# Causal mask of self-attention: from mask matmuls on the scores to a zeroing of the exponentials

**Profile.** How to read it: one execution, slowest core, us unless ns; L and a number is a source line. 1 busy time by engine, 2 the same in 40 slices (tenths; PEclk the granted TensorE clock), 3 DMA queues, 4 the chain that set the end, 5 groups by cost and what they waited for, 6 DMA issues and landing times. The chain is left out here.

```text
span 1609.2 us, 23346 instructions
## 1 busy us (share of the span) xinstructions
PE 1231.3 (77%) x7412; PEld 710.3 (44%) x7442; DVE 1103.1 (69%) x2072; ACT 872.1 (54%) x1426; POOL 928.5 (58%) x963
## 2 busy tenths in 40 slices
PE   4689889989987398999863677269999999456542
PEld 2234433444432254566562576135555555234421
DVE  1699999989989336888815366456776766258772
ACT  3786687687684023444411466126666666346663
POOL 1688989989878302443415355286666661136664
PEclk9799999999999779999965899679999999755565
DMA  4131231231230300000064300100000000100000
GB/s 130 69 105 41 79 112 47 78 112 47 72 106 7 80 0 15 21 22 28 14 145 179 91 24 26 45 11 11 15 15 15 15 9 8 34 20 19 16 14 20
DMA packets 70442, 77.19 MB, mean 48 GB/s; under 512 B 9376, under 2 KB 59232, under 8 KB 69824
## 3 DMA queue, kind: packets, MB, share of 16 engines
q1 hardware_dynamic: 66880, 69.23, 14.3%
q0 software_dynamic: 2304, 4.79, 0.8%
q10 hardware_dynamic: 1152, 1.85, 0.3%
HBM read 59.71 MB, written 16.14 MB: 47 GB/s over the span
## 5 line engine op out<-in xcount | busy, mean ns | idle before, releaser
L656 POOL TENSOR_TENSOR mb_g<-mb_h,mb_crep 128x1024 f32<-128x1024 f32 x128 | 300.3, 2357 | 61.7 <-DVE mb_h L587 53.0
L587 DVE TENSOR_TENSOR_SCAN mb_h<-mb_dA,mb_dBx 128x1024 f32<-128x1024 f32 x128 | 291.4, 2276 | 9.4 <-issue 8.6
L350 PE MATMUL mb_yps<-mb_g,mb_ident 128*128 128x512 f32 x512 | 252.3, 617 | 28.3 <-POOL mb_g L656 28.2
L580 DVE TENSOR_TENSOR mb_dBx<-mb_du,mb_dBx 128x1024 f32<-128x1024 f32 x128 | 154.8, 1210 | 39.8 <-POOL mb_du L688 32.6
L460 ACT ACTIVATE mb_dA<-mb_dl,mb_a_neg 128x510 f32<-128x510 f32 x256 | 166.4, 710 | 24.1 <-DVE mb_h L587 23.8
L1933 DVE TENSOR_REDUCE sa_mx<-sa_mps 128x3 f32<-128x384 f32 x256 | 130.5, 551 | 54.7 <-PE sa_mps L1743 52.5
L1860 ACT ACTIVATE sa_p<-sa_sps 128x384 f32<-128x384 f32 x256 | 112.2, 493 | 95.5 <-PE sa_sps L1759 93.8
L350 PEld LDWEIGHTS mb_yps<-mb_g,mb_ident 128*128 128x128 f32 x512 | 97.6, 194 | 123.5 <-issue 69.5
L990 POOL TENSOR_TENSOR xa_e<-xa_e,xa_rc 128x1024 f32<-128x1024 f32 x32 | 60.2, 1902 | 113.6 <-DVE xa_rc L965 113.6
L337 PE MATMUL mb_dBx<-mb_bc,mb_sel 128*128 128x512 bf16 x234 | 73.7, 391 | 15.9 <-DVE mb_h L587 14.7
L2589 POOL TENSOR_SCALAR tl_hq<-tl_hr 128x512 bf16<-128x512 f32 x32 | 61.5, 1921 | 18.2 <-ACT tl_hr L2358 16.2
(11 more groups left out here) (369 smaller groups left out, 3024.5 us busy)
## 6 DMA issues: line engine op xcount, KB each, us to landing
mb_crep<-mb_c_rows SPq DMA_DIRECT2D x64, 512.0 KB, 4.0
ff_w<-ff_w_w SPq DMA_DIRECT2D x2, 2048.0 KB, 12.9
x_sorted<-ff_xs SPq DMA_DIRECT2D x1, 2640.0 KB, 17.9
ff_xs<-x_sorted SPq DMA_DIRECT2D x10, 264.0 KB, 5.3
mb_xt<-x SPq DMA_DIRECT2D x8, 256.0 KB, 4.2
x<-mb_xo SPq DMA_DIRECT2D x8, 256.0 KB, 2.3
xa_xt<-x SPq DMA_DIRECT2D x16, 128.0 KB, 2.1
x<-xa_xo SPq DMA_DIRECT2D x16, 128.0 KB, 1.8
```

The costliest lines, as they stand in the source:

```text
L350: m = pe.matmul(yps[:], ident[:], g[S % R][:, e, :], start=False, stop=(i == Q - 1 and e == 1))
L580: V.tensor_tensor(dBx[S % RP][:], du[j][:].unsqueeze(1).broadcast_to([P, 2, N]), dBx[S % RP][:], ALU.mult).then_inc(dBx_done, 1)
L587: V.tensor_tensor_scan(h[S % R][:].rearrange("p e n -> p (e n)"), dA[S % R][:].rearrange("p e b t -> p (e b t)"), dBx[S % RP][:].rearrange ...
L656: G.tensor_tensor(g[S % R][:], h[S % R][:], crep[:, 2 * i:2 * i + 2, :], ALU.mult).then_inc(g_done, 1)
```

**Starting point.**

| what | before |
|---|---|
| time, median of 3 runs | 1613.86 us (1608.05 to 1614.35) |
| the profiled execution's own time | 1611.13 us |
| its span | 1609.2 us |
| busy over the span: PE, DVE, ACT, POOL | 77%, 69%, 54%, 58% |
| score matmuls of self-attention, first to last start | 1081.0 to 1381.2 us |
| matmul groups of the score mask | 256 (two in each pair), 256 columns each |
| exponentials | 256 of 128x384, 494 ns each between 1140 and 1300 us |

**Task.**

```python
q, k = apply_rope(q, cos, sin), apply_rope(k, cos, sin)
scores = einsum('bhqd,bhkd->bhqk', q, k) / sqrt(8)
scores = where(tril(ones((T, T))), scores, -inf)
out = einsum('bhqk,bhkd->bhqd', softmax(scores), v)
x = layernorm(x + out @ Wo.T + bo)
```

**Patch.** The score-mask matmuls are gone, and the two score matmuls of a head are complete by themselves. VectorE takes each quad's exponentials in columns 128 to 383, caps them at 3e38 (a masked score can be large, and its exponential infinite) and multiplies them with a tile of ones and zeros, in place (`keep`). The value matmuls wait for it rather than for the exponentials, are placed one step later (odd c instead of even), as are the copies of their results, and `p` has three buffers instead of two. The mask on the scores for the maxima stays.

```diff
-    MR, XR, XBR, VR, KR = 3, 3, 6, 5, 3
+    MR, XR, XBR, VR, KR, PR = 3, 3, 6, 5, 3, 3
+    BIG = 3e38
...
-        p = [s.sb(f"p{k}", [P, 4, 384]) for k in range(2)]
+        p = [s.sb(f"p{k}", [P, 4, 384]) for k in range(PR)]
...
+        def quad_of(i, c):
+
+            return (i - 1, c // 2 - 2) if c >= 4 else (i - 2, c // 2 + 2)
...
                     pe.matmul(sps[hh][:, 0:T], kT[u % KR][rows[hh], a, P:T], qmT[u % 2][rows[hh], a, :],
-                              start=True, stop=False)
+                              start=True, stop=True)
                 for hh in range(2):
-                    pe.matmul(sps[hh][:, T:3 * P], kT[u % KR][rows[hh], a, 0:P], qmT[u % 2][rows[hh], a, 0:P],
-                              start=False, stop=False)
-                for hh in range(2):
-                    m = pe.matmul(sps[hh][:, P:3 * P], identb[:], mask_k[:], start=False, stop=True)
+                    m = pe.matmul(sps[hh][:, T:3 * P], kT[u % KR][rows[hh], a, 0:P], qmT[u % 2][rows[hh], a, 0:P],
+                                  start=True, stop=True)
                 m.then_inc(S_mm, 1)
...
-                pe.wait_ge(exp_done, NH * u + 4 * q + 4)
+                pe.wait_ge(kept, QUADS * u + q + 1)
...
-                if c % 2 == 0:
-                    uv, q = (i - 1, c // 2 - 2) if c >= 4 else (i - 2, c // 2 + 2)
+                if c % 2 == 1:
+                    uv, q = quad_of(i, c - 1)
                     if on(uv):
                         values(uv, q)
...
-                ahead(sc, val_mm, QUADS * u + q - 1)
-                A(p[q % 2][:, h % 4, :], sps[h % 2][:, 0:3 * P], ACT.Exp).then_inc(exp_done, 1)
+                ahead(sc, val_mm, QUADS * u + q - PR + 1)
+                A(p[(QUADS * u + q) % PR][:, h % 4, :], sps[h % 2][:, 0:3 * P], ACT.Exp).then_inc(exp_done, 1)
...
-                if c == 6 and on(i - 1):
+                if c == 7 and on(i - 1):
                     take_values(i - 1, 0)
-                if c == 2 and on(i - 2):
+                if c == 3 and on(i - 2):
                     take_values(i - 2, 1)
...
+            def keep(u, q):
+                dve.wait_ge(exp_done, NH * u + 4 * q + 4)
+                diagonal = p[(QUADS * u + q) % PR][:, :, P:3 * P]
+                V.scalar_tensor_tensor(diagonal, diagonal, BIG, keep_k[:].unsqueeze(1).broadcast_to([P, 4, 2 * P]),
+                                       ALU.min, ALU.mult).then_inc(kept, 1)
...
                 if on(i):
-                    top_of(i, 2 * c), top_of(i, 2 * c + 1)
+                    top_of(i, 2 * c)
+                if c % 2 == 0 and on(quad_of(i, c)[0]):
+                    keep(*quad_of(i, c))
+                if on(i):
+                    top_of(i, 2 * c + 1)
```

More of the change, by code:

```diff
@@ L1609, in attn_stage @@
         mask_q = s.sb("mask_q", [P, 2, P], BF16)
-        mask_k = s.sb("mask_k", [P, 2, P], BF16)
+        keep_k = s.sb("keep_k", [P, 2 * P])
         wqkv = s.sb("wqkv", [P, 3 * D])
@@ L1660, in attn_stage @@
         r_done, stat_own, var_done, std_own = s.sem("r_done"), s.sem("stat_own"), s.sem("var_done"), s.sem("std_own")
-        shift_done, xo_done = s.sem("shift_done"), s.sem("xo_done")
+        shift_done, xo_done, kept = s.sem("shift_done"), s.sem("xo_done"), s.sem("kept")
         block = s.block()
         loads = [(ident, w["ident"]), (wqkv, w["wqkv"]), (bqkv, w["bqkv"]), (rcos, w["rcos"]), (rsin, w["rsin"]),
-                 (identb, w["identb"]), (mask_q, w["mask_q"]), (mask_k, w["mask_k"]), (woT, w["woT"]), (bo, w["bo"])]
+                 (identb, w["identb"]), (mask_q, w["mask_q"]), (keep_k, w["keep_k"]), (woT, w["woT"]), (bo, w["bo"])]
         LOADED = 16 * len(loads)
@@ L1766, in values @@
                 pe.wait_ge(v_done, u + 1)
-                pe.wait_ge(exp_done, NH * u + 4 * q + 4)
+                pe.wait_ge(kept, QUADS * u + q + 1)
                 for j in range(4):
-                    pe.matmul(ops[VS * j:VS * j + VS, q % 2, :], vs[u % VR][:, 0, 4 * q + j, :], p[q % 2][:, j, 0:T],
+                    pe.matmul(ops[VS * j:VS * j + VS, q % 2, :], vs[u % VR][:, 0, 4 * q + j, :], p[(QUADS * u + q) % PR][:, j, 0:T],
                               start=True, stop=False)
@@ L1772, in values @@
                     m = pe.matmul(ops[VS * j:VS * j + VS, q % 2, 0:P], vs[u % VR][:, 1, 4 * q + j, :],
-                                  p[q % 2][:, j, T:3 * P], start=False, stop=True)
+                                  p[(QUADS * u + q) % PR][:, j, T:3 * P], start=False, stop=True)
                 m.then_inc(val_mm, 1)
@@ L2703, in attn_layout @@
         "identb": bf16_bits(np.eye(P)),
-        "mask_q": np.stack([mask, mask], 1), "mask_k": np.stack([mask.T, mask.T], 1),
+        "mask_q": np.stack([mask, mask], 1), "keep_k": np.tile(np.triu(np.ones((P, P), np.float32)), (1, 2)),
         "wqkv": np.concatenate([p["WQ_w"].T, p["WK_w"].T, p["WV_w"].T], 1),
```

**Outcome.** New time over old: 1.0224, so slower.

The change makes the kernel slower. The median is 1648.82 us (1642.3 to 1652.86, 4 runs) against 1613.08 us before (1608.05 to 1614.35, 4 runs), a ratio of 1.0224 with a 95% interval of 1.0183 to 1.0264, or about 36 us. The forecast was 1606 us, in a range from 1593 to 1619 us.

A forecast was written before the change was run, and what follows sets the result against it. The prediction took TensorE as the limit before and VectorE after: 1614 us, less 10 us from the new floor, plus 5 us for waits left, less 3 us at the stage's drain, gave 1606 us, range 1593 to 1619 us.

The forecast's parts named there:

- TensorE sets the pace: Self-attention stage before the change: TensorE busy for 235 of 240 us from 1100 to 1340 us, at full granted clock.
- the score mask costs it about 0.27 us a pair: TensorE in self-attention: removing two 256-column mask matmuls per pair saves 0.27 us, 35 us over 128 pairs.
- VectorE would become the limit: Self-attention, same 240 us of work: VectorE grows by 64 to 232 us, TensorE falls by 28 to 208 us.
- The step that failed: VectorE in self-attention: 64 new in-order operations of 128x1024 f32 at 1.25 us each, 80 us in the stage.
- A second term: VectorE in self-attention: waits for TensorE's maxima largely vanish, but with three maxima banks 5 us is charged for those left.
- the small gain that was forecast: Whole kernel: 1606 us against 1614 us before; faster by over 0.5% given a chance of 0.46.
- The slow case named in the forecast: Operation of 1.35 us or more between the maxima holds their banks: near 1623 us; chance of over 0.5% slower 0.17.

**Why the prediction was wrong.**

**What holds.** The forecast said that TensorE sets the pace, that the score mask costs it about 0.27 us a pair, and that VectorE would become the limit. In the trace before, TensorE was busy for 235 of 240 us, and with the later value matmuls and the third buffer, but the mask left on TensorE, the kernel took 1611.1 us against 1611.1 us for the kernel before. Where a mask had taken 0.32 us ahead of the value matmuls, these now follow at once. After the change VectorE is the fullest engine, with 213 us of 240 against TensorE's 200.

**The step that failed** is the cost of the new operation on VectorE: 1.25 us for each zeroing and nothing for its neighbours, so that VectorE grows to 232 us of 240 and the stage still gains. It was taken from VectorE's rows alone and took no account of GpSimd, which was busy for 159 of the same 240 us in the same memory. The nearest row of that size, 1.22 us, gave the undisturbed length well (1217 ns at the median), but not the disturbed one: it had one input in PSUM, while the zeroing has both in SBUF.

**A second term was too small**, too: the 5 us charged for waits that are left. With a maximum of the same columns in the zeroing's place, a pass of 1.21 us that nothing stretched, VectorE was still idle for 19 us of 240, and the kernel took 1616.6 us instead of the forecast 1606 us.

**The main cause** of the 36 us is that VectorE's zeroing and GpSimd's operations hold each other up. The zeroing takes 1193 ns at best, 1363 ns in the mean and up to 1733 ns. Two of GpSimd's three casts of 128x512 take 1485 and 1600 ns at the median, where they took 609 and 610 ns before. GpSimd's splits of the keys now fall on the small operations by which VectorE negates the maxima, and three of these, 216 to 241 ns long at the median before, take 450 to 692 ns. Two of these three, which multiply the maxima by -1, read a single tensor from SBUF, so two inputs aren't needed for such a hold. Why the splits fall there was not taken apart: with the zeroing cut to 8 columns the casts were back at 612 ns, yet the first of the three still took 485 ns.

Two runs show it from both sides. With a maximum of the same 1024 columns instead of the zeroing (1209 ns, one input from SBUF, almost no output) the kernel took 1616.6 us, and all these durations went back, though VectorE was then busier, 221 instead of 213 us of 240. With the zeroing whole but GpSimd's work on queries, keys and values cut to a quarter or less, the changed kernel took 1591.3 us, against 1601.7 us for the kernel before with the same cut. So writing the whole output isn't what costs the time. The two runs don't take away the same: the maximum removes the collision and is worth 32 us, but leaves the kernel 5 us above the one before. The cut also shortens GpSimd's own work, on which ScalarE waited 14.1 us of 240 with the maximum and 0.9 us with the cut. With the pass in place, the small gain that was forecast came only with both gone.

The Trainium skill, page "SBUF — State Buffer", section "Who interferes with whom", states that a VectorE instruction with two SBUF inputs contends with a GpSimd instruction that reads SBUF. The same page of the Trainium skill, section "SBUF: two separate sides", states that whichever of the two starts first keeps the shared ports for its whole length. The trace agrees: a zeroing that began 0.02 us behind a GpSimd subtraction took 1.73 instead of 1.21 us, and the GpSimd cast begun during it took 1.49 instead of 0.61 us. The first of these sections of the Trainium skill has `tensor_reduce` never contend on this chip; the maximum, with the casts beside it at 612 ns, agrees too.

**How it becomes 36 us.** Against the run with the maximum, the zeroing costs VectorE 87.2 instead of 77.4 us in the stage, and the six small operations of the negation 35.9 instead of 24.2 us. That is 21.5 us in VectorE's own line. The other 11 us of the 32 between these two kernels are not divided further; the trace shows three things behind them. TensorE waits longer for the maxima (19.2 instead of 10.9 us of 240) and for ScalarE's copies of the results (12.6 instead of 8.5 us). Those copies stand behind a normalisation on ScalarE that waits for GpSimd (19.2 instead of 14.1 us). And TensorE's own pace suffers: the mean granted clock of the stretch is 0.95 instead of 0.99, and TensorE is busy for 277.7 instead of 268.7 us with the same matmuls of the 128 pairs. In this line of the timeline after (start us, us, and idle before), TensorE has been idle for 1.79 us, waiting for VectorE's maxima. Its score matmuls then take 0.40 us a group instead of 0.28, and the granted clock from 1204.1 to 1206.0 us is 0.50, the lower of its two levels (1.2 GHz):

```profile
1204.11 0.40 PE L1742 MATMUL sa_mps<-sa_kT,sa_qT 64*128 64x256 bf16 x2 [1.79 <-DVE sa_mx L1936]
```

**The rivals.** The order of the work costs nothing by itself (1611.1 us). The zeroing standing between two maxima isn't the main cause either: behind both, the kernel took 1657.9 us. VectorE's plain time is the smaller part. With the zeroing cut to 8 columns the kernel took 1596.6 us, with the maximum 1616.6 us and with the zeroing 1648.8 us: about 20 us for a pass of that length, and 32 us more for the zeroing. Of the 5 us that the maximum leaves over the kernel before only the place is seen, the waits for maxima and copied results; no run took them apart.

**The slow case named in the forecast**, a zeroing of 1.35 us or more ending near 1623 us, came true in its condition (1.36 us in the mean) but not its price. It priced half a microsecond a sequence on the maxima banks. The contention also lengthened what the change didn't touch, on both engines, and the pairs of a sequence took 337.8 / 16 = 21.1 us instead of 18.8 us.

**The hint was in the trace before.** One of the small operations of the negation had a median of 216 ns but a maximum of 493 ns:

```profile
L1949 DVE TENSOR_TENSOR sa_mx<-sa_mx,sa_qs x16: 215/216/493, 1074.5 to 1365.1; 128x32 f32<-128x32 f32 x16
```

The one long execution is that of the first sequence, at 1074.5 us, when GpSimd was at its casts of the keys; the other 15 took 0.21 to 0.22 us, and with GpSimd's work cut the maximum was 218 ns. So before the change it hardly mattered, because the negation and GpSimd's splits fell together for the first sequence alone. A plainer sign stood in the cross-attention of the same trace, in an operation of 2 columns with one input:

```profile
L142 DVE TENSOR_SCALAR xa_mv<-xa_mv x16: 169/1056/1262, 635.3 to 813.9; 128x2 f32<-128x2 f32 x16
```

The one that began at 708.08 us took 0.99 us and ended 0.02 us after a GpSimd multiplication that had started before it.

**What to carry to other kernels.**

Before moving work to VectorE, count which inputs come from SBUF, and look at what GpSimd does at that time: with 64 passes of 1.2 us and two SBUF inputs, beside a GpSimd that was two thirds busy, the kernel ended 36 us later here, and with one-input maxima of the same length 5 us later. One input is no safeguard for every operation: small one-input operations were held here too. Compare minimum, median and maximum of one group in the trace; here a wide spread on one shape was the sign of the collision, on both engines. A floor from summed durations tells what a change could gain only if those durations stay what they are and no waits are left: here VectorE idled for 19 us of 240 even without the collision.

**What the runs showed of the hardware that was not expected.**

- The hold is not a small tax. A GpSimd cast of 128x512 went from 609 to 1485 ns at the median, and a VectorE operation of only 32 columns from 216 to 692 ns; in the timeline shown it ended 0.07 us after the GpSimd subtraction that had started before it.
- A faster GpSimd was worth more to the changed kernel than to the one before: the cut saved 57 us there (1648.8 to 1591.3 us) and 8 us here (1609.6 in the same comparison to 1601.7 us), although GpSimd is the busiest engine in neither. Not all of the 57 us is the collision, since the cut also spared ScalarE its waits for GpSimd.
- One input from SBUF did not free VectorE of the hold: in the kernel before, an operation of 128x2 with one input took 169 ns at best and 1056 ns at the median.
- The zeroing wasn't free of the hold even with GpSimd's work cut: one GpSimd subtraction of 128x32 still took 1272 ns at the median there, with 243 ns at best, and the longest zeroing took 1435 ns.
